# Attention head rows on every third of 24 partitions, and the mask matmuls of the maxima ahead of those of the scores

### Which function is being tuned?

```python
q, k, v = (split_heads(q), split_heads(k), split_heads(v))   # 16 heads of width 8
q = _apply_rope(q)
k = _apply_rope(k)
scores = jnp.einsum('bhqd,bhkd->bhqk', q, k) / jnp.sqrt(jnp.float32(D_K))
scores = jnp.where(causal, scores, -jnp.inf)
attn = _my_softmax(scores, axis=-1)       # subtracts the row maximum, exp, divides by the sum
ctx = jnp.einsum('bhqk,bhkd->bhqd', attn, v)
```

### What was edited?

Slot k of the head rows, formerly partitions 8k to 8k+7 of its group of 32, now goes to partitions k, k+3, ..., k+21; the matmuls still contract over the same 24 partitions, with the same products in another order. In each chunk the two mask matmuls that finish `mx` are issued before the two that finish `st`, each pair with its semaphore.

```diff
-                            dst = qk[j * HROWS + k * DK:j * HROWS + (k + 1) * DK, pn]
+                            dst = qk[j * HROWS + k:j * HROWS + KROWS:3, pn]
                             sp.dma_start(dst.bitcast(F32), src.bitcast(F32)).then_inc(sem(f"kq{pair}"), 16)
...
+                    if top:
+                        for jj in range(2):
+                            i = mm(corners(mx[:, jj, :]), ident_b[:], mask_b[:, 1], start=False, stop=True)
+                        i.then_inc(sem("max"), 1)
                     if core:
                         for jj in range(2):
                             i = mm(corners(st[:, jj, :]), ident_b[:], mask_b[:, 0], start=False, stop=True)
                         i.then_inc(sem("st"), 1)
-                    if top:
-                        for jj in range(2):
-                            i = mm(corners(mx[:, jj, :]), ident_b[:], mask_b[:, 1], start=False, stop=True)
-                        i.then_inc(sem("max"), 1)
```

### What does the profiler show before the change?

One profiled execution on the slowest core, in us unless ns is written; L12 is line 12 of the kernel. 1 busy time (PEld: TensorE's weight loads), 2 busy tenths in 40 slices (PEclk: granted clock), 3 DMA queues, 4 the chain that ended last, 5 costly groups with the idle time before them and its releaser, 6 DMA issues. The chain is left out here.

```text
span 663.8 us, 16604 instructions
## 1 busy us (share of the span) xinstructions
PE 517.4 (78%) x4582; PEld 387.5 (58%) x4583; DVE 424.5 (64%) x1147; ACT 316.0 (48%) x667; POOL 302.6 (46%) x511
## 2 busy tenths in 40 slices
PE   1377588878897888888868788497999999999920
PEld 0244355555565555565545444356999999999910
DVE  3245275777777667766765242666878888888815
ACT  1102254555655545655544643343666666666610
POOL 3315033566666565555552524243444444444436
PEclk9999697999999889988987987698999999999975
DMA  7337421343333344333340001861122212111137
GB/s 215 42 41 235 142 44 39 56 70 64 71 61 55 56 64 65 60 55 56 64 75 11 30 20 33 328 207 29 40 57 58 57 53 59 55 53 55 47 124 256
DMA packets 43222, 53.15 MB, mean 80 GB/s; under 512 B 7490, under 2 KB 35207, under 8 KB 42801
## 3 DMA queue, kind: packets, MB, share of 16 engines
q1 hardware_dynamic: 32992, 36.24, 24.2%
q0 software_dynamic: 4960, 13.82, 6.8%
q10 hardware_dynamic: 5232, 2.63, 1.4%
HBM read 26.04 MB, written 12.14 MB: 58 GB/s over the span
## 5 line engine op out<-in xcount | busy, mean ns | idle before, releaser
L784 DVE TENSOR_REDUCE m<-mx 128x6 f32<-128x768 f32 x128 | 122.3, 956 | 99.1 <-PE mx L1132 96.8
L612 ACT ACTIVATE prob<-st 128x768 f32<-128x768 f32 x128 | 103.8, 811 | 131.2 <-PE st L1128 129.1
L573 POOL DMA_INDIRECT ydram<-yo,xr x75 | 74.1, 987 | 107.5 <-ACT yo L733 104.6
L1121 PE MATMUL st<-qk 26*128 26x256 f32 (+1 forms) x512 | 59.4, 309 | 61.0 <-DMA qk<-mT 26.7
L1121 PEld LDWEIGHTS st<-qk 26*128 26x128 f32 x512 | 41.2, 194 | 93.6 <-issue 32.4
L1125 PE MATMUL mx<-qk 24*128 24x128 f32 (+1 forms) x512 | 68.8, 349 | 13.7 <-DMA qk<-hl 8.9
L477 POOL DMA_INDIRECT routed<-pay,pos_i x64 | 65.2, 1018 | 18.8 <-issue 18.6
L722 ACT ACTIVATE gl<-fgl 128x384 f32<-128x384 f32 x75 | 39.4, 525 | 51.6 <-DVE fgl L1043 51.6
L1361 PE MATMUL pv<-we,actT 128*128 x450 | 62.4, 275 | 1.2 <-ACT actT L726 1.2
L1361 PEld LDWEIGHTS pv<-we,actT 128*128 128x128 f32 x450 | 60.6, 191 | 1.7 <-issue 1.7
L1150 PE MATMUL pv<-prob,vaug 128*18 128x256 f32 (+1 forms) x1024 | 57.7, 346 | 0.0
(11 more groups left out here) (161 smaller groups left out, 1194.9 us busy)
## 6 DMA issues: line engine op xcount, KB each, us to landing
qk<-hl SPq DMA_DIRECT2D x192, 64.0 KB
xr<-routed SPq DMA_DIRECT2D x77, 65.0 KB, 1.8
we<-in_we POOLq DMA_DIRECT2D x1, 4608.0 KB, 17.4
be_row<-in_be SPq DMA_DIRECT2D x1, 4608.0 KB, 19.8
be_row<-ydram SPq DMA_DIRECT2D x16, 256.0 KB, 5.0
we<-in_we SPq DMA_DIRECT2D x1, 2304.0 KB, 8.3
x2T_all<-x2T SPq DMA_DIRECT2D x16, 128.0 KB, 2.1
out<-be_row ACTq DMA_DIRECT2D x8, 256.0 KB, 3.5
```

Source lines behind the costliest of these rows:

```text
L573: gp.indirect_dma_start(out=ydram, out_offset=bass.IndirectOffsetOnAxis(ap=xr[:, k, D:D + 1].bitcast(U32), axis=0), in_=yo[:, k, :], in_of ...
L612: sc.activation(prob[:, c % 4], st[:, :, 0:PCOLS], ACT.Exp).then_inc(sem("exp"), 1)
L784: ve.tensor_reduce(m3[:, c // 4, first:first + 2, :], mx[:, :, 0:3 * P].rearrange("p b (k c) -> p b k c", k=3), AX.X, ALU.max, negate=True ...
L1121: mm(st[:, jj, cols], qk[rows, p, g, 1, keys], qk[rows, p, g, 0, kb * P:S], start=(kb == 0), stop=False)
```

### What were the times without the change?

| | value |
|---|---|
| median of 3 runs | 662.71 us (658.84 to 668.9) |
| profiled execution, its own time | 665.98 us |
| its span | 663.8 us |
| mean granted TensorE clock | 0.925 |
| busy over the span: PE, DVE, ACT, POOL | 78%, 64%, 48%, 46% |
| DMA queue q1 (SyncE's transfers among others) | 36.24 MB, 24.2% of 16 engines |
| first scores of chunks waiting for the DMA qk<-mT, 100 to 380 us | PE 17.3 us in 11 times, the longest 2.0; weight loads 7.2 us in 5 |
| the same, for the DMA qk<-hl | PE 8.8 us in 9 times |
| the same, for VectorE's maxima | PE 18.2 us in 54 times |
| chunk 1 of two steps that follow each other | starts at 225.34 and 245.92 us, a step of 20.58 us |

### What was expected?

TensorE was taken to pace the attention, with waits between chunks and a larger one at chunk 0 for the maxima. 662.7 - 10 (mask order) - 25 (chunk 0's wait) gave about 628 us, 8 times in 10 between 606 and 656.

### Did it help?

New time over old: 0.9396, so faster.

The changed kernel takes 621.07 us (median of 4 runs, 618.52 to 627.4) against 663.61 us (median of 4, 658.84 to 668.9) for the kernel before: ratio 0.9396, 95% interval 0.9294 to 0.9497. The forecast of 628 us, range 606 to 656, holds it.

The account below looks back on a forecast made before the run.

Parts of the forecast that it names:

- The reading of the backlog: DMA engines 62% busy for 98 GB/s: slow head-row writes to 8 adjacent partitions; over 24, maxima land some 2 us sooner.
- chunk 0's wait: At each step's start, TensorE idles 1.97 us for the maxima DMAs; spreading the head rows was to save 25 us.
- The cut: 35 us lowered to 25: SyncE's 0.75 us per head-row DMA and the last four, needed by chunk 1, would bind next.
- The part with the clock: After chunk 0's idle time the granted clock fell to 0.50; avoiding this saves another 1 us in about half the steps.
- The term of the mask order: Between chunks, reduction before Exp saves about 0.15 us, four to six times a step: 9 to 14 us, counted as 10.
- the forecast case: Head-row writes drain faster when spread, so both savings count: about 628 us; otherwise only some 5 us, about 657 us.

### Why was the prediction right?

- **The main cause.** The gain comes from the head rows' writes. With the spread alone the kernel took 628.68 us against 664.84, and a step of the attention 17.6 us instead of 20.0. Eight adjacent partitions are written slowly: in transfers timed alone, six of 128 KB took 15.95 us to adjacent rows and 8.13 us to every third, and six of the kernel's own shape 8.89 and 6.6 us. The two small DMAs of the maxima came behind this work and landed 4.6 us after their issue, when TensorE had stood for 1.97 us before chunk 0. After the change chunk 0 starts 2.7 us after their issue and waits for no DMA. As a check, leaving out eight of the twelve head-row DMAs with the rows still adjacent gave 628.78 us, the same as the spread: it was the backlog of DMA work and not how matmuls read the rows.
- **What the prediction left out: the head rows themselves were late too.** It put the whole wait of chunk 0 down to the maxima, as the profile does, which names the transfer that landed last. But chunk 0 waits for six of the head-row DMAs as well. By the semaphore records of the trace before, these were still landing at 241.35 us, 5.0 us behind their last issue, and the maxima until 242.02, where chunk 0 started at 242.38; in most steps the maxima came 0.6 to 0.8 us behind the head rows. With the maxima alone on time, more than 1 us of the 1.97 would have been left. After the change the last such head rows are recorded 1.7 us behind their issue (229.64 us in a step whose chunk 0 starts at 231.91). So the gain needed faster writes of the head rows, not only maxima that come sooner; the spread gives both.
- **The reading of the backlog held, its reason as well.** The prediction took the DMA engines at 62% busy for 98 GB/s as slow writes to too few partitions. The Trainium skill, page "SBUF — State Buffer", section "Door 1: The DMA port swizzle (why `[64,N]` ≈ `[32,N]`)", says that four neighbouring partitions and the four 32 further share a port, and puts a port at 27.2 GB/s. The transfers timed alone agree: adjacent rows (two such groups) got 56 GB/s, every 32nd partition of 128 (two) 57 GB/s, every sixteenth (four) 109 GB/s.
- **The term that was mis-sized: chunk 0's wait, 25 us; measured 34 to 36.** With the spread alone the gain is 34 us by the ratio and 36 us by the medians. The prediction counted 35 us for the wait and the lost clock (2.5 us in each of 14 steps) and cut them to 25 because SyncE's issue and the last four head-row DMAs would bind next. They did not: the waits for head rows fell with the rest, from 9.5 us in 10 times to 1.5 us in 3. The cut was the failed step. That the uncut 35 us comes so near is in part luck: of the 36.0 us between the profiled executions before and with the spread alone 29.9 lie between the first and the last scores, 2.7 ahead of them, where the pipeline fills, and 3.4 behind them, in code that the change leaves alone. A step lost 2.4 us, where 2.5 were forecast. The part with the clock held too: from 200 to 300 us the granted clock was 0.93 before and 1.00 after, of full speed 2.4 GHz, where in a step of before, behind 2 us without a matmul, it stood at 0.50 (1.2 GHz) for a while.
- **The term of the mask order, 10 us; measured 6 to 8, but only with the other.** It brings 628.68 down to 621.07 us when the spread is in (the ratio from 0.9492 to 0.9396), and a step from 17.6 to 17.07 us. In the middle steps a chunk lost 0.08 us (2.10 to 2.02), not the 0.15 forecast: the Exp now ends last, and TensorE started 0.13 us behind its end (210.48 to 210.61), where behind the reduction's end it had started after 0.05 us (236.33 to 236.38). In the last steps chunks that had taken 2.19 us took 1.97, more than forecast. The two errors in the size of a chunk partly cancel.
- **The step that was wrong outside the forecast case.** The prediction said that if the spread did not help, some 5 us of the mask order would be left, about 657 us. The mask order alone took 669.16 us, ratio 1.0108 (1.0039 to 1.0177). Its steps took 20.0 us as before: chunks of 2.02 us were there, but the wait for the maxima grew from 43.5 to 57.8 us over the trace. While a transfer paces the step, a shorter chunk only lengthens the wait. Why it is 1% slower and not equal stays open; in the profiled pair the loss sits in the last step, at a granted clock of 0.50 instead of 1.00.
- **A rival that fell.** That the maxima only stood in the wrong queue: issued on GpSimd's queue, with rows adjacent, they landed 5.8 us after their issue, and the kernel took 690.77 us against 664.84. The Trainium skill, page "DMA: Bandwidth & Descriptors", section "Issuing engines are not separate DMA queues", says that the transfers of all engines run on the same 16 DMA engines and interleave; the trace agrees in that the head rows that chunk 0 also needs were still landing at 259.84 us, 5.0 us behind their last issue, as before. How much of the maxima's 5.8 us is GpSimd's own delay was not separated.
- **Where the errors went.** The two terms were 25 and 10 us forecast, 34 to 36 and 6 to 8 measured: one too small by some 10, the other too large by 2 to 4. The forecast of 628 us was 7 us high.

### What carries over to other kernels?

When a small transfer lands late, ask what was issued ahead of it on any queue, and look at the time of a packet as well as at the bytes: 78 ns against 55 ns for the same packets was the sign. A transfer that writes few partitions should reach many groups of four (with p and p+32 counted as one); where rows may stand in any order, as those that a matmul contracts over, a partition stride cost the matmuls nothing here. Where one instruction waits for several transfers, ask when each of them landed and not only the last: the others can be nearly as late. Remove the wait that paces the loop first: the order of the masks was worth 6 to 8 us behind that and nothing, or slightly less than nothing, ahead of it.

### What did the runs show of the hardware?

- Transfers that reached two groups gave 56 and 57 GB/s and those that reached four gave 109 GB/s, whether the rows in a group were neighbours or 32 apart. I had expected four neighbours, one group, to take twice the time of every 32nd partition of 128, two groups; they took 9.77 and 8.90 us. Six transfers of four neighbours, each to another group, reached 50 GB/s together, nearly twice what one group of the other series got.
- In the middle steps TensorE started 0.13 us behind the end of an Exp and 0.05 us behind the end of VectorE's reduction, so two consumers that end together by the timeline need not release it together. The delays are not fixed: in the last steps of the attention it started 0.08 us behind an Exp (278.84 to 278.92 us after the change) and 0.15 us behind a reduction (282.67 to 282.82 us with the spread alone). What sets them was not looked at.
